# Products of 1, 3, 32 and 64 rows padded to 128, and more filler products in the first stages

### Which function is being tuned?

```python
# 1 (SCAN): gated scan over 256 tokens, D = 128
g = sigmoid(x @ Wg + bg);  h_t = (1 - g_t) * h_{t-1} + g_t * x_t;  out = h @ Wout.T + bout
# 2 (CHOOSE): per token and group of 64, the hidden unit with the largest mask logit; F = 512
mask = argmax((x @ m1 @ m2 + mb) by group);  out = relu(x @ w1)[mask] @ w2[mask] + b2
# 3 (ATTEND): causal attention with rotary embedding, 16 heads of 64
out = softmax(mask(rope(q) @ rope(k).T / 8)) @ v @ wo.T
# 4 (GELU): feed-forward with low-rank weights of rank 32
out = gelu(x @ U1 @ V1 + b1) @ U2 @ V2 + b2
```

### What was edited?

The tiles that hold the narrow operands get 128 partitions, and VectorE writes zeros to the partitions that are not used; the products then run over all 128 rows. Loads into tiles that were cleared in whole wait for the clearing. Three places get more filler products, and one place gets fillers that had none before (with a wait for the bank that they write to).

```diff
-        ones3 = sb("ones3", [3, P], BF16)
+        ones3 = sb("ones3", [P, P], BF16)
-        bout = sb("bout", [1, D])
-        ones = sb("ones", [1, P])
+        bout = sb("bout", [P, D])
+        ones = sb("ones", [P, P])
-        bias3 = sb("bias3", [3, BIAS_ROWS], BF16)
-        m1T = sb("m1T", [DH, D])
-        m2 = sb("m2", [DH, F])
+        bias3 = sb("bias3", [P, BIAS_ROWS], BF16)
+        m1T = sb("m1T", [P, D])
+        m2 = sb("m2", [P, F])
...
@@ sync
-            for dst, name in ((bout, "bout"), (woutT, "woutT")):
-                sp.dma_start(full(dst), a[name]).then_inc(s_scan_w, 16)
+            sp.wait_ge(cleared, 1)
+            for dst, name in ((bout[0:1, :], "bout"), (full(woutT), "woutT")):
+                sp.dma_start(dst, a[name]).then_inc(s_scan_w, 16)
...
+            sp.wait_ge(rank_cleared, 1)
+            for dst, name in ((u1T, "u1T"), (v1, "v1"), (u2T, "u2T"), (v2, "v2")):
+                sp.dma_start(dst[0:RANK, :], a[name]).then_inc(s_rank_w, 16)
@@ vector
-            dve.memset(ones[:, :], 1.0)
-            dve.memset(ones3[:, :], 1.0).then_inc(consts_set, 1)
+            dve.memset(ones[:, :], 0.0)
+            dve.memset(ones3[:, :], 0.0)
+            dve.memset(bout[:, :], 0.0)
+            dve.memset(bias3[:, :], 0.0)
+            dve.memset(m1T[DH:, :], 0.0)
+            dve.memset(m2[DH:, :], 0.0)
+            dve.memset(b2_gated[:, :, :], 0.0).then_inc(cleared, 1)
+            dve.wait_ge(cleared, 1)
+            dve.memset(ones[0:1, :], 1.0)
+            dve.memset(ones3[0:3, :], 1.0).then_inc(consts_set, 1)
             dve.wait_ge(s_x[0], 16)
...
             dve.tensor_tensor(silu[:, :, :], cT[:, :, :], silu_gate[:, :, :], ALU.mult).then_inc(silu_done, 1)
+            for tile in (u1T, v1, u2T, v2):
+                last = dve.memset(tile[:, :], 0.0)
+            last.then_inc(rank_cleared, 1)
             dve.wait_ge(s_x[1], 16)
@@ tensor
             modulation_products(SCAN)
-            keep_warm(5, 2)
+            keep_warm(5, 4)
             pe.wait_ge(s_ident, 16)
             to_d_major(SCAN, 0, halves(bank[0]))
...
                 find_z(r)
+            pe.wait_ge(consts_set, 1)
             pe.wait_ge(s_scan_w, 32)
             scan_bias(0)
...
             turn_hits(0, 1, 5)
+            keep_warm(3, 4)
             to_d_major(CHOOSE, 1, halves(bank[4]))
...
             last.then_inc(uv_ps, 1)
+            pe.wait_ge(each["gated"][0], nth("gated", CHOOSE))
+            keep_warm(1, 3)
             to_d_major(ATTEND, 0, halves(bank[6]))
...
             pe.wait_ge(L[ATTEND]["v"][0], 4)
-            keep_warm(7, 4)
+            keep_warm(7, 7)
             to_d_major(ATTEND, 1, halves(bank[7]))
```

More of the change, by code:

```diff
@@ L104, in program @@
         woT = sb("woT", [P, PAIRS, D])
[L105 to L108, removed]
+        u1T = sb("u1T", [P, D])
+        v1 = sb("v1", [P, F])
+        u2T = sb("u2T", [P, F])
+        v2 = sb("v2", [P, D])
         b1 = sb("b1", [P, FC])
@@ L113, in program @@
         b2 = sb("b2", [1, D])
-        b2_gated = sb("b2_gated", [1, ROWS, D])
+        b2_gated = sb("b2_gated", [P, ROWS, D])
         woT_gated = w_attn[:, 0, :].rearrange("p (c d) -> p c d", c=PAIRS)
@@ L179, in program @@
         consts_set = sem("constants_set")
+        cleared = sem("unused_rows_cleared")
+        rank_cleared = sem("low_rank_rows_cleared")
         silu_gated = sem("silu_sigmoid")
@@ L266, in _ @@
             for dst, name in ((m1T, "m1T"), (m2, "m2")):
-                sp.dma_start(full(dst), a[name]).then_inc(s_m12, 16)
+                sp.dma_start(dst[0:DH, :], a[name]).then_inc(s_m12, 16)
             for n in (CHOOSE, ATTEND, GELU):
                 load_modulation(n)
-            for dst, name in ((bout, "bout"), (woutT, "woutT")):
-                sp.dma_start(full(dst), a[name]).then_inc(s_scan_w, 16)
+            sp.wait_ge(cleared, 1)
+            for dst, name in ((bout[0:1, :], "bout"), (full(woutT), "woutT")):
+                sp.dma_start(dst, a[name]).then_inc(s_scan_w, 16)
             for dst, name in ((w1, "w1"), (first, "first")):
@@ L285, in _ @@
             sp.dma_start(full(woT), a["woT"]).then_inc(s_woT, 16)
-            for dst, name in ((u1T, "u1T"), (v1, "v1"), (u2T, "u2T"), (v2, "v2"), (b1, "b1"), (b2, "b2")):
+            sp.wait_ge(rank_cleared, 1)
+            for dst, name in ((u1T, "u1T"), (v1, "v1"), (u2T, "u2T"), (v2, "v2")):
+                sp.dma_start(dst[0:RANK, :], a[name]).then_inc(s_rank_w, 16)
+            for dst, name in ((b1, "b1"), (b2, "b2")):
                 sp.dma_start(full(dst), a[name]).then_inc(s_rank_w, 16)
@@ L699, in _ @@
             for r in range(ROWS):
-                pool.tensor_tensor(b2_gated[:, r, :], b2[:, :], gate[0:1, GELU, r, :], ALU.mult).then_inc(b2_gate_in, 1)
+                pool.tensor_tensor(b2_gated[0:1, r, :], b2[:, :], gate[0:1, GELU, r, :], ALU.mult).then_inc(b2_gate_in, 1)
             gate_down(0)
@@ L885, in scan_bias @@
             def scan_bias(r):
-                pe.matmul(bank[SCAN_Y[r]][:, 0:T], ones[:, :], bout[:, :].unsqueeze(1).to_broadcast([1, NT, D]),
+                pe.matmul(bank[SCAN_Y[r]][:, 0:T], ones[:, :], bout[:, :].unsqueeze(1).to_broadcast([P, NT, D]),
                           start=True, stop=False)
@@ L958, in feed_out @@
                 pe.wait_ge(L[CHOOSE]["picked"][r], 2)
-                pe.matmul(bank[1 + 2 * r][:, 0:T], ones3[:, :], bias3[:, F:F + D].unsqueeze(1).to_broadcast([3, NT, D]),
+                pe.matmul(bank[1 + 2 * r][:, 0:T], ones3[:, :], bias3[:, F:F + D].unsqueeze(1).to_broadcast([P, NT, D]),
                           start=True, stop=False)
@@ L1018, in down_bias @@
                 pe.wait_ge(b2_gate_in, r + 1)
-                pe.matmul(bank[DOWN_Y[r]][:, 0:T], ones[:, :], b2_gated[:, r, :].unsqueeze(1).to_broadcast([1, NT, D]),
+                pe.matmul(bank[DOWN_Y[r]][:, 0:T], ones[:, :], b2_gated[:, r, :].unsqueeze(1).to_broadcast([P, NT, D]),
                           start=True, stop=False)
```

### What did one profiled run look like?

How to read it: one execution, slowest core, us unless ns; L and a number is a source line. 1 busy time by engine, 2 the same in 40 slices (tenths; PEclk the granted TensorE clock), 3 DMA queues, 4 the chain that set the end, 5 groups by cost and what they waited for, 6 DMA issues and landing times.

```text
span 135.8 us, 2644 instructions; the slowest of 8 cores (129.4 to 135.8 us)
## 1 busy us (share of the span) xinstructions
PE 120.3 (89%) x832; PEld 90.9 (67%) x832; DVE 98.9 (73%) x360; ACT 71.6 (53%) x216; POOL 72.8 (54%) x75
## 2 busy tenths in 40 slices
PE   5979999947977999589999999999999999669892
PEld 2364488733856986367778887788877766558681
DVE  2476725998999497988877797777998876747531
ACT  4014026134451733566778666786667697651440
POOL 5239224694771047959785985556766830432500
PEclk9999999999995599999999999999999999999999
DMA  3780039980000000000000000000000000000011
GB/s 103 150 233 8 1 86 320 290 249 0 0 0 0 0 0 0 5 2 0 0 5 0 5 0 0 5 0 2 0 2 5 0 0 5 0 2 0 0 43 39
DMA packets 3386, 5.30 MB, mean 39 GB/s; under 512 B 789, under 2 KB 2332, under 8 KB 3372
## 3 DMA queue, kind: packets, MB, share of 16 engines
q1 hardware_dynamic: 3132, 5.06, 13.0%
q0 software_dynamic: 96, 0.07, 0.3%
q10 hardware_dynamic: 144, 0.00, 0.1%
HBM read 4.86 MB, written 0.26 MB: 38 GB/s over the span
## 4 chain that ended last, share of the span: by engine, by line
PE 66%; DVE 20%; issue 4%; DMA 3%; ACT 2%; POOL 1%; SPq 1%; POOLq 1%; DVEq 0%; ACTq 0%
PE bank L1094 9%; PE bank L1064 8%; PE bank L1076 7%; DVE xn L328 6%; PE bank L1119 6%; DMA x<-in_x_dram 3%; PE bank L830 3%; PE bank L831 3%; PE bank L832 3%; PE bank L863 3%; PE bank L851 3%; PE bank L1079 3%; PE bank L1034 2%; PE bank L1027 2%; PE bank L886 2%
## 5 line engine op out<-in xcount | busy, mean ns | idle before, releaser
L658 POOL TENSOR_TENSOR rope_b<-rope_s,rope_tab 128x512 f32<-128x512 f32 x16 | 20.5, 1279 | 20.6 <-DVE rope_s L476 20.6
L667 POOL TENSOR_TENSOR qk<-rope_a,rope_b 128x512 f32<-128x512 f32 x15 | 19.2, 1282 | 1.2
L782 ACT ACTIVATE turned<-bank 128x512 f32<-128x512 f32 x32 | 17.4, 596 | 4.2 <-PE bank L1079 4.0
L1094 PE MATMUL bank<-turned,val 128*64 128x256 f32 (+1 forms) x128 | 13.9, 338 | 2.9 <-ACT turned L782 1.8
L791 ACT ACTIVATE probs<-bank,nmax 128x256 f32<-128x256 f32 x32 | 15.4, 480 | 0.0
L602 POOL TENSOR_TENSOR rstd<-var_eps,minus_half 128x2 f32<-128x2 f32 x8 | 5.8, 723 | 17.3 <-DVE var_eps L321 17.3
L789 ACT ACTIVATE probs<-bank,nmax 128x128 f32<-128x128 f32 x32 | 11.8, 370 | 5.8 <-DVE nmax L497 5.8
L1094 PEld LDWEIGHTS bank<-turned,val 128*64 128x64 f32 x128 | 8.1, 136 | 10.2 <-issue 6.7
L497 DVE CUSTOM_DVE_ANT_0 bank<-bank,causal 128x256 f32<-128x256 f32 x32 | 14.9, 465 | 0.0
L1064 PE MATMUL bank<-qk 64*128 64x128 f32 (+1 forms) x128 | 14.8, 350 | 0.0
L1076 PE MATMUL bank<-ident,probs 128*128 128x128 f32 x96 | 13.2, 273 | 0.0
(11 more groups left out here) (142 smaller groups left out, 294.3 us busy)
## 6 DMA issues: line engine op xcount, KB each, us to landing
w_attn<-in_w_attn_dram SPq DMA_DIRECT2D x3, 512.0 KB, 6.6
wmod<-in_wmod_dram SPq DMA_DIRECT2D x4, 192.0 KB, 4.6
w<-in_w_dram SPq DMA_DIRECT2D x2, 256.0 KB, 5.8
rope_tab<-in_rope_dram SPq DMA_DIRECT2D x1, 512.0 KB, 8.5
woT<-in_woT_dram SPq DMA_DIRECT2D x1, 512.0 KB, 9.9
x<-in_x_dram SPq DMA_DIRECT2D x2, 128.0 KB, 3.9
out_dram<-x SPq DMA_DIRECT2D x2, 128.0 KB, 1.7
m<-in_m_dram SPq DMA_DIRECT2D x1, 128.0 KB, 3.8
```

The lines of the kernel that those rows point to most:

```text
L658: pool.tensor_tensor(rope_b[:, u % 2, :], rope_s[:, u % 2, :], rope_tab[:, 2:4, :].rearrange("p a t -> p (a t)"), ALU.mult)\
L667: pool.tensor_tensor(qk[:, u % QK_DEPTH, :], rope_a[:, u % 2, :], rope_b[:, u % 2, :], ALU.add)\
L782: act.activation(turned[:, h % 4, :], bank[TURN_BANKS[side]][:, :], ACT.Copy).then_inc(turned_out, 1)
L1094: last = pe.matmul(bank[WEIGH_BANK][side, kt * P:T], val[:, t, kt, head * DH:(head + 1) * DH], turned[:, h % 4, 2 * kt * P:(2 + kt) * P], ...
```

### How fast was the old version?

| what | value |
|---|---|
| time, median of 3 runs | 138.32 us (138.04 to 139.29) |
| the profiled execution's own time | 137.55 us |
| its span on the slowest core (core 1) | 135.8 us |
| spans of the 8 cores | 129.4 to 135.8 us |
| mean granted TensorE clock, core 1 / lowest / highest | 0.975 / 0.922 / 0.975 |
| PE, PEld, DVE, ACT, POOL busy | 120.3, 90.9, 98.9, 71.6, 72.8 us |
| PE share of the chain that ended last | 66% |
| PE busy in 0 to 10 / 10 to 24 / 24 to 55 us | 7.67 / 14.00 / 25.59 us |
| VectorE idle before the statistics of row 0, from 1.67 us | 2.41 us |

### Faster or slower?

Faster: a run takes 4.3% less time than it did.

The changed kernel takes 132.25 us (median of 4 runs, 131.94 to 132.46); the kernel before took 138.62 us on the same chip (138.04 to 139.29). The ratio is 0.957, with an interval of 0.953 to 0.961.

A forecast was written before the change was run, and what follows sets the result against it. The prediction took TensorE, paced by its clock, to bound the first third: 138.3 - 3.5 (first slow stretch) - 1.8 (second) + 0.4 (memsets, fillers) = 133.4 us, range 129.8 to 137.5 us.

The forecast's parts named there:

- The clock, not the amount of work, bounds the first stages.: First third of the program: TensorE bounds the kernel and its clock decides the pace, about half speed near 22 us.
- The clock will rise sooner and stay up.: TensorE's clock: with all 128 rows busy and idle stretches cut by added fillers, it rises sooner and stays up.
- The stretch at half speed from 14.58 to 23.2 us: TensorE almost without a gap: 8.6 us would be 4.3 us at full speed; 3.5 us counted, as VectorE partly sets pace.
- The second slow stretch: Two slow slices, 6.8 us, opening before the transpose at 41.67: at most 3.4 us to be won, 1.8 us counted.
- Memsets and fillers: Added cost of 0.4 us: low-rank set's clearing memsets 0.1 to 0.3 us, fillers at half speed perhaps 0.2 us.
- The sum: Whole kernel: 138.3 - 3.5 - 1.8 + 0.4 = 133.4 us.
- Padding and fillers were counted as one effect: TensorE's products: padding fills all 128 rows and fillers cut idle stretches, together raising the clock; no separate sizes given.
- The rival, that idle stretches and not narrow rows hold the clock down,: Idle stretches and f32 work hold TensorE's clock; memsets and fillers only delay: about 140 us; slower by over 1%, 0.09.

### Why was the prediction right, and where a term was off?

The main cause of the outcome: in the kernel before, TensorE ran 6.8 us and more of the first stages, until 20.7 to about 23 us, at 1.2 GHz on some of the cores. In the profiles of the kernel before and of the one to which only the memsets that zero the unused rows were added, a product of 64 rows took 2.07 us (on one core 1.32 us) on exactly the eight cores with spans of 134.0 to 136.1 us, and 1.12 us on the other eight, with spans of 129.4 to 132.3 us. Over 22 executions of the kernel before, 80 of 176 core spans were 133.5 us or more, at least two in each execution; with the change 0 of 32 were. The time is that of the slowest core, so taking away the long cores took 138.62 us to 132.25 us.

- **The clock, not the amount of work, bounds the first stages.** Right. With these memsets alone, without padding and without the added fillers, the kernel took 139.05 us beside 138.96 us before, and one of its long cores had its clock at 0.50 while TensorE was busy 4.00 of 4.00 us, in two windows of 4 us in a row. On the profiled core the product `m1 @ m2` went from 2.07 to 1.02 us with twice the rows. The Trainium skill, "TensorE: Matmul & The Clock Gate", section "What's actually happening", says that half rate is the default and that activity releases it. The trace agrees: the program's first eight fillers come 0.43 us apart, the seven at 50.27 us 0.22 us. That page's "HAM oscillation" explains a relapse to half rate by waits between bursts of products; the long core above stayed at half without any wait in those 8 us, so waits do not explain the stay.
- **"The clock will rise sooner and stay up."** Half right. On the profiled core it was up by 8.4 us in place of about 23 us, and on six of the eight cores it then stayed up (128.0 to 128.6 us). The profiled core, the slowest of the eight with 130.4 us, fell to half twice more, from 20.9 to 24.3 and from 37.9 to 41.3 us.
- **The stretch at half speed from 14.58 to 23.2 us was counted as 3.5 us.** The stretch itself gave that: from `m1 @ m2` to the next sublayer's transpose the core took 4.9 us in place of 8.4 us. What the sum left out is the time before it. TensorE was at half speed from its first product on, so the changed kernel was already 1.6 us ahead at `m1 @ m2`; with 0.5 us lost again behind the transpose, the lead at the first logits product was 4.7 us.
- **The second slow stretch was counted as 1.8 us.** Mis-sized the other way: on the profiled core the lead grew by only 0.7 us. The slow stretch is still there, with the clock at half for 3.4 us (37.9 to 41.3) in place of 6.8 us (40.4 to 47.3). On the other seven cores of the changed kernel it is gone.
- **Memsets and fillers were counted as a cost of 0.4 us.** Not confirmed: with the memsets alone the kernel took 139.05 against 138.96 us, a difference far inside the spread of its executions (137.92 to 139.84 us). The cost of the fillers was not measured by itself.
- **The sum.** That it came so close is partly luck. The terms that were off partly cancelled: the profiled core gained 5.4 us where the sum had 4.9 us. The median gained another 1.0 us, since other executions of the kernel before were longer than the profiled one (137.55 us against a median of 138.62 us).
- **Padding and fillers were counted as one effect.** That hid the most useful fact: for the long stretch up to 22 us they replace each other. Padding alone took 133.21 us, the fillers alone 133.45 us, neither 139.05 us. With the first two of the added fillers alone, two runs took 133.94 and 134.08 us and two others, in which long cores were left, 138.93 and 145.89 us. In the second stretch they do not replace each other: the clock fell there on 6 of 8 cores with padding alone, on 4 of 8 with the fillers alone, and on 1 of 8 with both, in one profile each.
- **The rival, that idle stretches and not narrow rows hold the clock down,** did not come about as a time of 140 us, as fillers are part of the change. As a cause it is neither shown nor ruled out: fillers alone were enough for most of the gain, but so was padding alone.

What remains open is why either half is enough. With either alone some cores still lost the full clock near 8 or 9 us; what their profiles lack is the stay at half up to 20 us and beyond. The profiles give a hint. With narrow products and no added fillers, four cores whose clock fell 0.3 to 0.5 us after the start of their first transpose had it back by 12.3 us, and four on which it fell 0.9 to 1.1 us after that start were at half until 22.0 to 22.6 us. With narrow first products and the added fillers at the start, the clock fell that early on eight cores, at most 0.3 us after that start, and was back on all of them by 12.1 us. So the fillers may act by when the clock falls, and padding by how soon it returns; no run tests this.

### What carries over to other kernels?

On several cores the time is the worst of several draws: look at the spans of all cores before reading the page of one, and ask in how many of them a slow stretch occurs, not only how long it is. When a change has two parts that aim at the same cause, test each alone and neither; here two filler products behind the first real ones took away most of the long cores (5 of 32 were left, in place of 30 of 56), and padding the products of 1, 3 and 64 rows in the first two sublayers added nothing that shows once the fillers were there (131.6 us without it, a ratio of 0.952 beside 0.957 with it). Once the clock is up, the limit moves: on a core that never fell, TensorE is busy 2.36 of 4 us from 16 to 20 us and VectorE 3.93, so this stretch is VectorE's now.

The window of core 5 of the changed kernel (128.0 us): busy time of TensorE's products, its weight loads, VectorE, ScalarE and GpSimd, then the granted clock, DMA share and GB/s:

```profile
16.00:20.00 4.00, 2.36 (x16) 1.71 (x16) 3.93 (x15) 1.43 (x5) 3.03 (x4) 1.00 0.80 244
```

### What did the runs show of the hardware?

The record of the granted clock can be wrong at the start of a program. In the kernel with only the clearing memsets added, core 2 took 136.1 us at a recorded mean of 0.975, and its window from 12 to 16 us gives a full clock (1.00):

```profile
12.00:16.00 4.00, 4.00 (x10) 1.99 (x10) 3.34 (x7) 0.72 (x2) 2.20 (x5) 1.00 0.00 0
```

In that stretch its 64-row product took as long as on a core that was recorded at 0.50. The timeline of core 2, then that of core 4 of the same kernel:

```profile
14.73 2.07 PE L923 MATMUL bank<-m,m1T 64*128 64x512 f32 x2
```

```profile
14.43 2.07 PE L923 MATMUL bank<-m,m1T 64*128 64x512 f32 x2
```

So in these profiles a core that has not yet left half speed shows as full until its first change is recorded, which came at 40.8 us on core 2; the product's own duration tells. The Trainium skill, "TensorE: Matmul & The Clock Gate", section "Seeing it yourself", warns that the clock events in a trace are not to be trusted fully, and these rows agree.
